# Layer-0 projection of a two-layer transformer kernel: x rows fetched further ahead, constants merged into the phase, V stored compactly, far keys derived in attention

## What was changed

- x rows: five buffers in place of three; in the steady state the load for tile 4G+r+7 is issued ahead of the stores of tile step 4G+r (before: tile 4G+r+5).
- Constants: their block is merged into the projection, so x and weight loads are issued first. The two broadcasts of `relvR` over 1024 columns are replaced by a 64-column operand read 16 times.
- wq and wk are loaded in quarters by output columns, wv behind them; the projection waits for a quarter at a time.
- ScalarE evicts k once. q and k of a head pair go out as one store of 256 KB, from four buffers. `k40` is made in attention from `k0` by a DVE add.
- V is stored without its 64 columns of ones: four tiles at a time, two stores of 1 MB with runs of 512 elements. In attention the DVE copies it into the 192-column tables; the ones are set there once.
- The v products of a tile follow its q and k products and the transposes of the next group's tile; the statistics run two tiles ahead and the inverse deviation one; the absolute sums are taken six in a group instead of one in each head pair.
- Memsets of two strips, of `rsb` and of the background tile are made as F32 or shorter.

```diff
-    buf("h_q", [NSEQ, NPAIR, 128, T])
-    buf("h_k0", [NSEQ, NPAIR, 128, T])
-    buf("h_k40", [NSEQ, NPAIR, 128, T])
-    buf("h_v0", [NSEQ, NPAIR, 128, NT * 192])
-    buf("h_v40", [NSEQ, NPAIR, 128, NT * 192])
+    buf("h_qk", [NSEQ, NPAIR, 128, 2, T])
+    buf("h_v", [NSEQ, NPAIR, 128, 2, T])
...
-    keep("bk40", [128, NPAIR], F32)
+    keep("dk", [128, 1], F32)
...
+        xt = [pr.sbuf(ps, f"a_x{i}", [128, D], F32) for i in range(NX)]
...
+        qkst = [pr.sbuf(ps, f"a_qk{i}", [128, 1024], BF16) for i in range(NS)]
+        vst = [[pr.sbuf(ps, f"a_v{i}_{j}", [128, NPAIR * 512], BF16) for j in range(2)] for i in range(2)]
...
+                for r in range(4):
+                    for j, n in enumerate(("wq", "wk")):
+                        g.dma_start(out=w[j][:].rearrange("p (k c) -> p k c", c=D)[:, :, r * 256:(r + 1) * 256],
+                                    in_=d[n].ap().rearrange("p (k c) -> p k c", c=D)[:, :, r * 256:(r + 1) * 256]
+                                    ).then_inc(wqk_ld[r], 16)
+                for k in range(NK):
+                    g.dma_start(out=w[2][:, k * D:(k + 1) * D],
+                                in_=d["wv"].ap()[:, k * D:(k + 1) * D]).then_inc(wv_ld, 16)
+                g.memset(zz[:], 0.0).then_inc(c_zz, 1)
...
+                def load(g):
+                    if g >= NTILE:
+                        return
+                    if g >= NX:
+                        s.wait_ge(xnb_ok, g - NX + 1)
+                        s.wait_ge(xqb_ok, g - NX + 1)
+                    s.dma_start(out=xt[g % NX][:],
+                                in_=d["x"].ap()[g // NT, (g % NT) * 128:(g % NT + 1) * 128, :]).then_inc(x_ld[g % NX], 16)
+
+                load(0)
+                load(1)
+                s.dma_start(out=t["ident"][:], in_=d["ident"].ap()).then_inc(c_id, 16)
+                load(2)
+                load(3)
...
+                for g in range(4, 7):
+                    load(g)
+                s.wait_ge(c_zz, 1)
...
                 for G in range(NG):
                     sq, qt = G // 4, G % 4
+                    cols = slice(qt * 512, (qt + 1) * 512)
+                    load(4 * G + 7)
                     s.wait_ge(tb_ev, 4 * G + 4)
-                    s.dma_start(out=d["h_xq0"].ap()[sq, :, :, qt * 512:(qt + 1) * 512],
+                    s.dma_start(out=d["h_xq0"].ap()[sq, :, :, cols],
                                 in_=xqT[G % 2][:].rearrange("p (k c) -> p k c", c=512)).then_inc(xq_st[G % 2], 16)
                     for r in range(4):
-                        if 4 * (G + 1) + r + 1 < NTILE:
-                            load(4 * (G + 1) + r + 1)
+                        if r:
+                            load(4 * G + r + 7)
                         for p in (2 * r, 2 * r + 1):
                             n = G * 8 + p
-                            cols = slice(qt * 512, (qt + 1) * 512)
-                            s.wait_ge(ev_act, 3 * n + 1)
-                            s.dma_start(out=d["h_q"].ap()[sq, p, :, cols], in_=qst[n % 2][:]).then_inc(q_st[n % 2], 16)
-                            s.wait_ge(ev_act, 3 * n + 2)
-                            s.dma_start(out=d["h_k0"].ap()[sq, p, :, cols], in_=k0st[n % 2][:]).then_inc(k0_st[n % 2], 16)
-                            s.wait_ge(ev_act, 3 * n + 3)
-                            s.dma_start(out=d["h_k40"].ap()[sq, p, :, cols], in_=k40st[n % 2][:]).then_inc(k40_st[n % 2], 16)
-                        m = 4 * G + r
-                        ch = m % NT
-                        s.wait_ge(v_ev, 2 * m + 2)
-                        for dst, src, sem in (("h_v0", v0st, v0_st), ("h_v40", v40st, v40_st)):
-                            s.dma_start(out=AP(d[dst].ap().tensor, sq * NPAIR * 128 * NT * 192 + ch * 192,
-                                               [[NT * 192, 128], [128 * NT * 192, NPAIR], [1, 192]]),
-                                        in_=src[m % 2][:].rearrange("p (a b) -> p a b", b=192)).then_inc(sem[m % 2], 16)
-                n = NG * 8
+                            s.wait_ge(ev_act, 2 * n + 2)
+                            s.dma_start(out=d["h_qk"].ap()[sq, p, :, :, cols],
+                                        in_=qkst[n % NS][:].rearrange("p (j c) -> p j c", c=512)).then_inc(qk_st[n % NS], 16)
+                    s.wait_ge(v_ev, 8 * G + 8)
+                    for j in range(2):
+                        s.dma_start(out=AP(d["h_v"].ap().tensor, sq * NPAIR * 256 * T + j * T + qt * 512,
+                                           [[2 * T, 128], [256 * T, NPAIR], [1, 512]]),
+                                    in_=vst[G % 2][j][:].rearrange("p (a b) -> p a b", b=512)).then_inc(v_st[G % 2], 16)
+                for i in range(NS):
+                    s.wait_ge(qk_st[i], 16 * NG * 8 // NS)
                 for i in range(2):
...
+                pe.wait_ge(c_id, 16)
                 for g in range(4):
                     flip(g)
-                pe.wait_ge(w_ld, 16 * 3 * NK)
                 for G in range(NG):
                     x_ = xnT[G % 2]
                     pe.wait_ge(ta_ev, 4 * G + 4)
                     for r in range(4):
+                        if G == 0:
+                            pe.wait_ge(wqk_ld[r], 32)
                         for p in (2 * r, 2 * r + 1):
                             for j in range(2):
                                 e = (G * 8 + p) * 2 + j
                                 if e >= 4:
-                                    pe.wait_ge(ev_act, 3 * (e // 2 - 2) + (1 if j == 0 else 3))
+                                    pe.wait_ge(ev_act, e - 3)
...
+                        if 4 * (G + 1) + r < NTILE:
+                            flip(4 * (G + 1) + r)
+                        if G == 0 and r == 0:
+                            pe.wait_ge(wv_ld, 16 * NK)
                         for hf in range(2):
                             i = (4 * G + r) * 2 + hf
                             if i >= 2:
...
-                        if 4 * (G + 1) + r < NTILE:
-                            flip(4 * (G + 1) + r)
...
+                a.wait_ge(c_done, 1)
                 for G in range(NG):
                     for r in range(4):
                         if 4 * (G + 1) + r < NTILE:
...
                             a.wait_ge(qk_ok, 2 * n + 1)
-                            if n >= 2:
-                                a.wait_ge(q_st[n % 2], 16 * (n // 2))
-                            a.activation(qst[n % 2][:], pq[(2 * n) % 4][:], AT.Identity,
+                            if n >= NS:
+                                a.wait_ge(qk_st[n % NS], 16 * (n // NS))
+                            a.activation(qkst[n % NS][:, 0:512], pq[(2 * n) % 4][:], AT.Identity,
                                          bias=t["bq"][:, p:p + 1]).then_inc(ev_act, 1)
                             a.wait_ge(qk_ok, 2 * n + 2)
-                            if n >= 2:
-                                a.wait_ge(k0_st[n % 2], 16 * (n // 2))
-                            a.activation(k0st[n % 2][:], pq[(2 * n + 1) % 4][:], AT.Identity,
+                            a.activation(qkst[n % NS][:, 512:1024], pq[(2 * n + 1) % 4][:], AT.Identity,
                                          bias=t["bk0"][:, p:p + 1]).then_inc(ev_act, 1)
-                            if n >= 2:
-                                a.wait_ge(k40_st[n % 2], 16 * (n // 2))
-                            a.activation(k40st[n % 2][:], pq[(2 * n + 1) % 4][:], AT.Identity,
-                                         bias=t["bk40"][:, p:p + 1]).then_inc(ev_act, 1)
-                            weigh(n - 8)
                         if 4 * (G + 1) + r < NTILE:
                             flipped(4 * (G + 1) + r)
+                        for n in range(6 * G + (0, 1, 3, 4)[r], 6 * G + (1, 3, 4, 6)[r]):
+                            weigh(n)
             blk.scalar(act_prog)
...
+                def tile(g):
+                    stats(g + 2)
+                    norm(g)
+                    inverse(g + 1)
+
+                stats(0)
+                stats(1)
+                inverse(0)
                 v.drain()
-                v.tensor_tensor(vrow0[:], vrow0[:], rvt[:], ALU.add)
+                tile(0)
                 v.drain()
-                stats(0)
-                for g in range(4):
-                    stats(g + 1)
-                    norm(g)
+                tile(1)
+                v.drain()
+                v.wait_ge(c_zero, 1)
+                v.wait_ge(c_ld, 16 * 15)
...
+                v.wait_ge(v_ld, 16)
+                for j, rel in ((1, rv40b), (0, rv0b)):
+                    v.tensor_tensor(vrow[j][:].rearrange("p (a b) -> p a b", b=64),
+                                    vrow[0][:].rearrange("p (a b) -> p a b", b=64),
+                                    AP(rel, 0, [[64, 128], [0, 16], [1, 64]]), ALU.add)
+                tile(2)
+                v.drain()
+                tile(3)
                 for G in range(NG):
```

(180 more changed lines are left out.)

50 lines of the change are left out of this document (28 added, 22 removed).

## What the kernel has to compute

```python
x = L0_attn_hidden_states                       # [16, 2048, 1024]
xn = _layernorm(x)
# layer 0 attention, 16 heads of 64, MAX_REL = 20
q, k, v = proj(Wq, bq), proj(Wk, bk), proj(Wv, bv)      # of xn
idx = jnp.clip(pos[None, :] - pos[:, None], -20, 20) + 20
attn = softmax((einsum('bhqd,bhkd->bhqk', q, k) + einsum('bhqd,qkd->bhqk', q, rel_k[idx])) / 8)
s = (einsum('bhqk,bhkd->bhqd', attn, v) + einsum('bhqk,qkd->bhqd', attn, rel_v[idx])) @ Wo.T + bo
g = _silu(_L0_ffn_ref(xn, L0_ffn_rhs))          # rows of xn quantised to int8 by their absmax
x = x + s * g
# layer 1: chunked linear attention, and a gate made of a ternary-weight bit-linear FFN
```

## Where the time went without the edit

| | |
|---|---|
| time, median of 3 (lowest, highest) | 5090.33 us (5080.98, 5096.88) |
| the profiled execution's own time | 5097.04 us |
| its span, slowest core (all 8: 4977.4 to 5095.2) | 5095.2 us |
| busy share of PE, DVE, ACT | 79%, 44%, 43% |
| end of the projection's last matmul | 877.0 us |
| DMA traffic of the core | 563.78 MB |
| granted TensorE clock, mean of the slowest core | 0.886 |

### Its profile

One profiled execution on the slowest core, in us unless ns is written; L12 is line 12 of the kernel. 1 busy time (PEld: TensorE's weight loads), 2 busy tenths in 40 slices (PEclk: granted clock), 3 DMA queues, 4 the chain that ended last, 5 costly groups with the idle time before them and its releaser, 6 DMA issues. The chain is left out here.

```text
span 5095.2 us, 71314 instructions; the slowest of 8 cores (4977.4 to 5095.2 us)
## 1 busy us (share of the span) xinstructions
PE 4011.1 (79%) x22970; PEld 1764.1 (35%) x22970; DVE 2251.1 (44%) x3855; ACT 2204.1 (43%) x2528; POOL 648.5 (13%) x810
## 2 busy tenths in 40 slices
PE   0655456688888988992794688669699999999999
PEld 0322223233333333330342333333244444444444
DVE  0423333345455544551666663666233333333333
ACT  0344434567677776771113544454322222222222
POOL 2000000111111111110003442244100000000000
PEclk9977678789999898995897778777899999999999
DMA  6466665455555545446465112211331011101100
GB/s 137 133 170 164 166 172 146 159 178 164 160 186 160 184 158 183 152 136 154 133 218 130 44 42 60 98 36 43 98 106 36 26 39 40 40 32 40 40 32 30
DMA packets 348541, 563.78 MB, mean 111 GB/s; under 512 B 175032, under 2 KB 249784, under 8 KB 332920
## 3 DMA queue, kind: packets, MB, share of 16 engines
q1 hardware_dynamic: 322456, 432.33, 28.7%
q0 software_dynamic: 25728, 126.89, 8.9%
HBM read 377.79 MB, written 194.97 MB: 112 GB/s over the span
## 5 line engine op out<-in xcount | busy, mean ns | idle before, releaser
L857 ACT ACTIVATE b_ex<-b_sc 128x1024 bf16<-128x1024 f32 x1024 | 997.2, 1036 | 371.7 <-PE b_sc L746 129.0
L787 PE MATMUL b_oo<-b_ex,b_v 128*128 128x512 bf16 (+4 forms) x2528 | 681.5, 357 | 50.8 <-DVE b_ea L911 32.5
L1949 PE MATMUL g_pgu<-g_wg,g_xq 128*128 128x512 fp8e4 x2048 | 486.3, 380 | 28.4 <-DMA g_wu<-h_wu 24.4
L1949 PE MATMUL g_pgu<-g_wu,g_xq 128*128 128x512 fp8e4 x2048 | 485.0, 380 | 0.0
L2050 DVE TENSOR_TENSOR g_gu<-g_pgu,g_sg 128x512 f32<-128x512 f32 x256 | 176.8, 691 | 649.9 <-PE g_pgu L1949 624.7
L2011 ACT ACTIVATE g_sg<-g_pgu,g_sga 128x512 f32<-128x512 f32 x256 | 175.7, 687 | 634.5 <-PE g_pgu L1949 634.5
L1977 PE MATMUL g_pd<-g_wd,g_hT 128*128 128x512 fp8e4 x2048 | 449.2, 380 | 1.1 <-DVE g_hT L2028 1.1
L746 PE MATMUL b_sc<-b_q,b_k 64*128 64x512 bf16 (+3 forms) x2432 | 423.5, 365 | 29.9 <-DVE b_t L874 25.3
L329 PE MATMUL a_tpa<-sb_ident,a_xnb 128*128 128x128 bf16 x256 | 30.0, 290 | 351.0 <-ACT a_xnb L379 351.0
L1977 PEld LDWEIGHTS g_pd<-g_wd,g_hT 128*128 128x128 bf16 x2048 | 200.8, 98 | 244.2 <-issue 3.8
L1949 PEld LDWEIGHTS g_pgu<-g_wu,g_xq 128*128 128x128 bf16 x2048 | 200.7, 98 | 243.4 <-issue 3.0
(11 more groups left out here) (229 smaller groups left out, 6088.3 us busy)
## 6 DMA issues: line engine op xcount, KB each, us to landing
h_v<-a_v SPq DMA_DIRECT2D x64, 384.0 KB, 13.2
b_v<-h_v SPq DMA_DIRECT2D x32, 768.0 KB, 9.3
h_t<-b_rsb SPq DMA_DIRECT2D x32, 768.0 KB, 5.8
b_t<-h_t SPq DMA_DIRECT2D x32, 768.0 KB, 8.8
a_x<-x SPq DMA_DIRECT2D x32, 512.0 KB, 11.5
q_w<-wg POOLq DMA_DIRECT2D x16, 1024.0 KB, 11.8
h_k<-a_k SPq DMA_DIRECT2D x128, 128.0 KB, 3.3
q_w<-wu POOLq DMA_DIRECT2D x16, 1024.0 KB, 11.0
```

Of the source, the lines that this page charges most:

```text
L787: ins = pe.matmul(o_[:, a:b], tab[:, ci * 192 + 64 * h:ci * 192 + 64 * h + 128], ex[u % NA][:, h * 512 + a:h * 512 + b], start=(ci == 0), ...
L857: a.activation(ex[u % NA][:], sc[u % 2][:], AT.Exp, scale=0.125).then_inc(ex_ok, 1)
L1949: ins = pe.matmul(pgu[bank][:], xqT[G % 2][:, k * 512 + r * 128:k * 512 + (r + 1) * 128], w_[:, k * INNER + c * 512:k * INNER + (c + 1) * ...
```

## Expected

The prediction took the layer-0 projection to be bound by a serial loop in which the DVE waits for x loads issued behind the v stores. Its terms: 5090 - 280 - 20 - 5 + 55 = 4840 us, range 4770 to 4945.

## On the chip

The edit saved 8.7% of the run time.

The changed kernel takes 4662.0 us (4632.3 to 4720.8) against 5085.7 us (5032.4 to 5096.9): ratio 0.9132, 95% interval 0.9051 to 0.9213. The profiled run has a span of 4630.8 us on its slowest core (5095.2 before).

What follows compares the result with a forecast made beforehand.

Steps and rivals of the forecast that it cites:

- what held the projection back: Layer-0 projection: a serial loop, the DVE waiting 17.82 and 20.51 us for x loads issued behind the v stores.
- The tiles, -280 us: Projection: 28 tiles ahead of the last four go from about 25.5 to 15.5 us each, 280 us less.
- What binds then: DMA, at 14 us a tile: Projection without the x wait: 3.3 MB a tile at 240 GB/s takes about 14 us, more than the PE.
- The start, -20 us: Projection's start: broadcasts holding it up go, but first v products still need all of wv; 20 us less.
- Memsets ahead of attention, -5 us: Ahead of attention: shorter memsets give 5 us.
- Attention, +30 us for the DVE's passes and +25 for contention and the clock: Attention: three added DVE passes a pair, 64 us in all, cost 30; contention and lower granted clock 25 more.
- The strongest way to slower: DMA queues saturate, projection keeps 25 us a tile, attention pays over 64 us: 5130 us; chance of slower 0.03.

## Afterwards

### Why the forecast missed

The direction was right, and so was what held the projection back; 4840 us was 178 us too slow, outside 4770 to 4945. The step that failed is attention, forecast 55 us slower and measured 97.2 us faster on the slowest core.

Main cause of the measured outcome: before, the load of each x row tile stood in the SyncE queue right behind the 768 KB V stores of a tile, the DVE waited for it (422.0 us from 150 to 800 us), and ScalarE and the PE waited for the DVE. Five buffers and earlier loads alone, put into the kernel before, bring the projection from 842.9 to 619.3 us and the kernel to 0.954 of its time; the whole change brings it to 519.9 us. The second part is attention, 110 us, of which the order in the same queue explains about half.

On the slowest core the span went from 5095.2 to 4630.8 us, 464.4 less where the sum had 250. Of the 214 us missed, attention is 152, the start 42, and all else 20. The terms of the sum read:

- *The tiles, -280 us.* From the first v product to the end of the projection: 717.8 us (159.1 to 876.9) before, 433.3 us (97.2 to 530.5) after, -284.5 us. The size was right partly by luck. Outside the last four tiles a tile came to about 24.2 us and 14.0 us where I took 25.5 and 15.5 (the last four taken at 10.36 us: (717.8 - 41.4) / 28 and (433.3 - 41.4) / 28), and the two errors cancel. The 717.8 us are also a slow reading: the same projection, in the kernel with only a load of attention moved, took 658.9 us on core 5 (153.7 to 812.6).
- *What binds then: DMA, at 14 us a tile.* No. An undisturbed tile takes 11.53 us, which is the PE's pace (I had put it at 12.4), and what lifts the mean to 14.0 is mostly the wait for x once in four tiles, 62.0 us in all or 2.2 us a tile. I took 240 GB/s, read from 10 us near the projection's end, for the most that DMA can move. That was a misreading. The kernel before itself moved more, here from 150 to 500 us by slices of 8.75 us, and so does the changed kernel, from 0 to 532 us by slices of 13.3 us:

```profile
GB/s 182 91 150 174 83 216 85 183 104 111 215 154 117 234 131 140 236 105 174 248 179 57 214 209 55 209 217 67 199 213 80 231 291 53 179 250 56 182 241 47
```

```profile
GB/s 172 143 170 242 271 203 306 180 182 262 137 284 273 238 119 249 317 239 205 172 291 230 237 131 275 330 215 178 214 332 227 177 188 373 133 196 125 340 306 59
```

  With the prefetch alone, 384-byte stores and all, it was 270 GB/s over 100 us at a share of 1.06 (the mean busy share of the 16 DMA engines). How much of the changed kernel's higher rate is owed to its longer stores is not shown. With the V stores made long and nothing else, cores 4 to 7 moved 185 GB/s at a share of 0.61, where short ones moved 187 GB/s at 0.65. The Trainium skill's page DMA: Bandwidth & Descriptors (Specifications) asks for at least 512 bytes a transfer for line rate and puts the fabric's ceiling at 435 GB/s. The trace agrees in direction with the first, by that small gain in share, and no slice goes beyond the second (373 GB/s at most).
- *The start, -20 us.* -61.9 us: the first v product begins at 97.2 instead of 159.1 us. It does wait for wv (25.2 us), as I said, but wv comes much earlier now that x and weights are issued first and the two broadcasts, which took 41.7 and 91.5 us to land, are gone. Which of these does it was not taken apart. This term was too small by 42 us.
- *Memsets ahead of attention, -5 us.* The lead, from the projection's last product to attention's first, went from 62.1 to 49.3 us, -12.8. What the memsets have in that was not tried alone.
- *Attention, +30 us for the DVE's passes and +25 for contention and the clock.* This is the step that failed: -97.2 us (1373.0 to 1275.8). Both halves were wrong. The three passes take 35.4 us in that stretch (20.7 for the two copies of V and 14.7 for the k add), not 64, and lie in the DVE's idle time: cut to a sliver they change attention by 6 us, less than cores differ. And I priced only what the change adds there, not what it takes off the queue. The five loads of the next head pair (3 MB) were issued just ahead of the read of the strips, for which the PE waited 50.7 us in 14 stops, and the granted clock of attention was 0.92. The change leaves three loads there (1.5 MB); 4.9 us of that wait are left, and the clock is 0.96. Moving one of the five (v40) in the kernel before, with no byte less, took 57 us off attention; putting 1.5 MB back into the changed kernel, 1 MB of it as a copy within DRAM, cost more than the gain (1387.5 us, from 1256.6). Attention did not change where only the projection was made dense (1361.0 us).
- *The rest:* gate and layer 1 differ by 8 us together, which I had at none.

The strongest way to slower, full queues that keep the wait, did not come, but half of it is real: with the prefetch alone the queues are full (a share of 1.06) and the projection stops at 619.3 us, though the wait for x is gone (2.2 us).

Prefetch and lighter stores are largely two cures of one wait: alone they give 224 us (prefetch) and 274 us (everything else), together 323 us. Nor does the length of the store's runs make the wait: at the same bytes, with runs of 3072 instead of 384 bytes, cores 4 to 7 took 817.0 us for the projection against 813.3 with short runs, in a kernel that differs from before only in attention. (The one profile of before itself read 851.0 there, and two profiles of one projection differ by as much.) Which part of "everything else" gives how much (V stored once in four tiles, 512 instead of 768 KB a tile, one k eviction and store fewer, the earlier start) was not taken apart, apart from the start (some 60 us) and from what the timeline shows of the grouping. In the kernel with the x loads put back, the wait for x is 115.2 us, nearly all of it once in four tiles, at the x load behind the V store, which points at the grouping.

How the 110 us of attention split between fewer bytes and their place in the queue is known only roughly: about half is place.

The order of the queue is also what the Trainium skill states, in DMA: Bandwidth & Descriptors (Queues, rings and completion order): transfers issued by SyncE share one row of rings, which each DMA engine consumes in order. The trace agrees. In the changed kernel with three x buffers and the late loads of before, three x loads in four have no V store right ahead, and the median of all is 5.3 us from issue to landing. The one behind a V store was issued at 339.55 us and the DVE could start on it at 355.38 us, 15.83 us later.

On the clock: the granted clock of attention is a mean over the two levels 1.2 and 2.4 GHz. It rose from 0.92 to 0.96 as the PE's idle time fell from 146.0 to 91.6 us, and was 0.90 when the wait was put back (79.0 us in 14 stops). That the gate follows how busy the PE has been is also said in the Trainium skill's TensorE: Matmul & The Clock Gate (What's actually happening); the trace agrees in direction.

### What to carry to other kernels

Read a queue as a serial resource: list what stands in front of each transfer that an engine waits for, and try what moving or grouping the bulky ones brings, besides making them smaller. A change that takes bytes out of one stage's stores also takes them out of the next stage's loads, so price what leaves that queue as well as the work that enters an engine, and look at whether that engine has idle time. A transfer rate read off one short stretch is not a ceiling: look at the busiest slices, and at more than one core. And before a difference between two profiles is put down to an edit, look at how far a stage with unchanged code differs between them; here that was up to 38 us of 850.

### What was not expected of the hardware

Short stops of the PE went with more lost time than their length. On core 5, one 768 KB load moved by some 18 us in the queue took 34.6 us of idle time off the PE in attention (141.4 to 106.8 us), in stops of a few us, and with it 32.3 us of busy time for the same 7820 matmuls (1231.2 to 1198.9 us), at a mean granted clock of 0.95 instead of 0.91.
